# A graph network's running maximum: run-ins from other partitions added by one-hot products, and the last slab in quarters

### What does this kernel compute?

```python
def _L1_gnn_ref(h, weight, bias, src, dst, rel):
    hw = jnp.einsum('ni,rio->rno', h, weight)
    msg = hw[rel, src] + bias[rel]
    agg = jax.ops.segment_max(msg, dst, num_segments=n)
    in_deg = jax.ops.segment_sum(jnp.ones((msg.shape[0],), dtype=jnp.int32), dst, num_segments=n)
    agg = jnp.where((in_deg > 0)[:, None], agg, 0.0)
    out = hw[-1] + agg + bias[-1]
    return jax.nn.relu(out)
...
h = jnp.maximum(_layernorm(x, axis=-1), 0.0)
x = x + _L1_gnn_ref(h, L1_gnn_weight, L1_gnn_bias, src, dst, edge_type_8)
```

### What does the change do?

What a run brings in from other partitions no longer goes through DRAM. `describe_edges` stores the last place of every node; `running_maximum` reads that list back onto all partitions and compares it with the place at which the partition's run-in ends, which makes a one-hot column for each node. A product of these columns with a column of ones tells which nodes have a run-in, early in the stage. After the join, products of the columns with the brought-in maxima spread them over the nodes in PSUM, and VectorE takes the maximum of each fetched tile and its spread tile. The last slab waits for its gathers, and is stored, in quarters of four edges. `finish` is merged into `running_maximum`.

```diff
 def describe_edges
...
+            sp.wait_ge(node_step.sem, PLACE_STEP)
+            sp.dma_start(dram["places"], place_f[:]).then_inc(kept, 16)
+            sp.wait_ge(kept, 16)
...
 def running_maximum, gpsimd
...
+                    landed = last_gathered[j // QUARTER] if s == LAST_SLAB else gathered[slot]
...
-            for slot in range(2):
-                pool.wait_ge(written[slot], 16 * (SLABS // 2))
-            pool.wait_ge(consts, CONSTS)
-            where = bass.IndirectOffsetOnAxis(ap=mem["run_in_end"][:, 0:1], axis=0)
-            nc.gpsimd.indirect_dma_start(out=fixed[:], out_offset=None, in_=dram["maxima"], in_offset=where,
-                                         bounds_check=NO_EDGE_ROW, oob_is_err=False).then_inc(fix_read, 16)
-            pool.wait_ge(join_step, JOINED)
-            nc.gpsimd.indirect_dma_start(out=dram["maxima"], out_offset=where, in_=fixed[:], in_offset=None,
-                                         bounds_check=NO_EDGE_ROW, oob_is_err=False).then_inc(fix_written, 16)
-            pool.wait_ge(fix_written, 16)
+            pool.wait_ge(zero_out, 16)
+            pool.wait_ge(written[0], 16 * (SLABS // 2))
+            pool.wait_ge(written[1], 16 * (SLABS // 2 - 1))
+            pool.wait_ge(last_written, 64)
+            for k in range(TILES):
+                nc.gpsimd.indirect_dma_start(
+                    out=result[:, k, :], out_offset=None, in_=dram["maxima"],
+                    in_offset=bass.IndirectOffsetOnAxis(ap=mem["node_place"][:, k:k + 1], axis=0)).then_inc(fetched[k // BATCH], 16)
...
 vector
...
                 for j in range(SLAB):
+                    if final and j % QUARTER == 0:
+                        dve.wait_ge(last_gathered[j // QUARTER], 16 * QUARTER)
...
             for slot in range(2):
                 maxima(0, slot, False)
-            with dve.Fori(1, SLABS // 2) as pair:
+            dve.wait_ge(places_in, 16)
+            v.tensor_scalar(ends_here[:], ends_here[:], mem["run_in_end"][:, 0:1], None, ALU.is_equal).then_inc(hot, 1)
+            dve.wait_ge(counted, 1)
+            v.tensor_scalar(no_run_in[:], psum[:, 0, 0:TILES], -1.0, 3.0e38, ALU.add, ALU.mult).then_inc(counted_read, 1)
+
+            with dve.Fori(1, SLABS // 2 - 1) as pair:
                 for slot in range(2):
                     maxima(pair, slot, True)
...
+            maxima(SLABS // 2 - 1, 0, True)
+            maxima(SLABS // 2 - 1, 1, True, final=True)
...
             v.tensor_tensor_scan(joined[:, 1:P + 1], keep[:], last[:], LOWEST, ALU.min, ALU.max).then_inc(join_step, 1)
             dve.wait_ge(join_turned, 3)
-            dve.wait_ge(fix_read, 16)
-            v.tensor_tensor(fixed[:], fixed[:], psum[:, 2, 0:FEAT], ALU.max).then_inc(join_step, 1)
+            v.tensor_copy(brought[:], psum[:, 2, 0:FEAT]).then_inc(join_step, 1)
+
+            for b in range(BATCHES):
+                tiles = slice(b * BATCH, (b + 1) * BATCH)
+                dve.wait_ge(fetched[b], 16 * BATCH)
+                for k in range(b * BATCH, (b + 1) * BATCH):
+                    dve.wait_ge(spread_done, k // 4 + 1)
+                    ins = v.scalar_tensor_tensor(out=result[:, k, :], in0=psum[:, 3 + k // 4 % SPREAD_BANKS, k % 4 * P:(k % 4 + 1) * P],
+                                                 scalar=no_run_in[:, k:k + 1], in1=result[:, k, :], op0=ALU.add, op1=ALU.max)
+                    ins.then_inc(taken, 1)
+                dve.wait_ge(taken, (b + 1) * BATCH)
...
 tensor
...
+            pe.wait_ge(hot, 1)
+            for k in range(TILES):
+                mm_ = mm(psum[:, 0, k:k + 1], ends_here[:, k * P:(k + 1) * P], ones[:], start=True, stop=True)
+            mm_.then_inc(counted, 1)
...
+            pe.wait_ge(join_step, 6)
+            for g, tiles in enumerate(groups()):
+                if g >= SPREAD_BANKS:
+                    pe.wait_ge(taken, 4 * (g - SPREAD_BANKS + 1))
+                for i, k in enumerate(tiles):
+                    mm_ = mm(psum[:, 3 + g % SPREAD_BANKS, i * P:(i + 1) * P], ends_here[:, k * P:(k + 1) * P], brought[:],
+                             start=True, stop=True)
+                mm_.then_inc(spread_done, 1)
...
 sync
...
+            places = dram["places"].rearrange("a c -> (a c)").unsqueeze(0)[:, :ROWS]
+            sp.dma_start(ends_here[:], places.broadcast_to([P, ROWS])).then_inc(places_in, 16)
...
+            for q in range(4):
+                sp.wait_ge(step, LAST_SLAB * SLAB + (q + 1) * QUARTER)
+                sp.dma_start(maxima[:, LAST_SLAB, q * QUARTER * FEAT:(q + 1) * QUARTER * FEAT],
+                             best[:, 1, q * QUARTER:(q + 1) * QUARTER, :].rearrange("p c f -> p (c f)")).then_inc(last_written, 16)
...
```

More of the change, by code:

```diff
@@ L579, in describe_edges @@
         slab_row = sb("slab_of_last_edge", [1, WINDOWS], I32)
+        kept = sem("places_kept")
         keys_in, iotas = sem("keys_again_in"), sem("iotas")
@@ L1534, in running_maximum @@
 def running_maximum(nc, mem, dram):
+    BATCH = 7
+    BATCHES = TILES // BATCH
+    QUARTER = SLAB // 4
     with ExitStack() as ctx:
@@ L1551, in running_maximum @@
         joined = sb("joined", [P, P + 1], F32)
-        fixed = sb("run_in_maxima", [P, FEAT], F32)
+        brought = sb("brought_in", [P, FEAT], F32)
+        ends_here = sb("run_in_ends_here", [P, ROWS], F32)
+        ones = sb("ones_column", [P, 1], F32)
+        no_run_in = sb("no_run_in_of_node", [P, TILES], F32)
+        result = sb("node_maxima", [P, TILES, FEAT], F32)
+        self_bias = sb("self_bias", [P, FEAT], F32)
         slot_read = [sem("gathered_read_0"), sem("gathered_read_1")]
         gathered = [sem("gathered_0"), sem("gathered_1")]
+        last_gathered = [sem(f"last_slab_gathered_{q}") for q in range(4)]
         consts = sem("max_constants")
@@ L1557, in running_maximum @@
         written = [sem("best_written_0"), sem("best_written_1")]
+        last_written = sem("last_slab_written")
         zero_out = sem("zero_row_out")
-        fix_read, fix_written = sem("run_in_read"), sem("run_in_written")
         join_step, join_turned = sem("join_step"), sem("join_turned")
-        psum, ident, h, w, base = mem["psum"], mem["ident"], mem["h"], mem["weight"], mem["base"]
-        self_bias = sb("self_bias", [P, FEAT], F32)
         self_bias_in, self_done, self_biased = sem("self_bias_in"), sem("self_done"), sem("self_biased")
-        CONSTS, JOINED = 5, 6
+        places_in, hot, counted = sem("places_in"), sem("ends_compared"), sem("run_ins_counted")
+        counted_read = sem("run_ins_read")
+        spread_done, taken = sem("run_in_spread"), sem("run_in_taken")
+        fetched = [sem(f"maxima_fetched_{n}") for n in range(BATCHES)]
+        out_step, out_done = Count(sem("finish_step")), sem("out_done")
+        psum, ident, h, w = mem["psum"], mem["ident"], mem["h"], mem["weight"]
+        x1, base = mem["x1"], mem["base"]
+        CONSTS = 5
+        LAST_SLAB = SLABS - 1
+        SPREAD_BANKS = 5
         block = ctx.enter_context(nc.Block())
@@ L1575, in _ @@
                     edge = s * SLAB + j
+                    landed = last_gathered[j // QUARTER] if s == LAST_SLAB else gathered[slot]
                     nc.gpsimd.indirect_dma_start(
                         out=rows[:, slot, j, :], out_offset=None, in_=dram["table"],
-                        in_offset=bass.IndirectOffsetOnAxis(ap=mem["table_index"][:, edge:edge + 1], axis=0)).then_inc(gathered[slot], 16)
-            for slot in range(2):
-                pool.wait_ge(written[slot], 16 * (SLABS // 2))
-            pool.wait_ge(consts, CONSTS)
-            where = bass.IndirectOffsetOnAxis(ap=mem["run_in_end"][:, 0:1], axis=0)
-            nc.gpsimd.indirect_dma_start(out=fixed[:], out_offset=None, in_=dram["maxima"], in_offset=where,
-                                         bounds_check=NO_EDGE_ROW, oob_is_err=False).then_inc(fix_read, 16)
-            pool.wait_ge(join_step, JOINED)
-            nc.gpsimd.indirect_dma_start(out=dram["maxima"], out_offset=where, in_=fixed[:], in_offset=None,
-                                         bounds_check=NO_EDGE_ROW, oob_is_err=False).then_inc(fix_written, 16)
-            pool.wait_ge(fix_written, 16)
+                        in_offset=bass.IndirectOffsetOnAxis(ap=mem["table_index"][:, edge:edge + 1], axis=0)).then_inc(landed, 16)
+            pool.wait_ge(zero_out, 16)
[6 more added lines that the diff above has]
+                    in_offset=bass.IndirectOffsetOnAxis(ap=mem["node_place"][:, k:k + 1], axis=0)).then_inc(fetched[k // BATCH], 16)
         @block.vector
@@ L1594, in _ @@
             v.memset(best[:, 1, SLAB - 1, :], LOWEST).then_inc(consts, 1)
-            v.memset(joined[:, 0:1], LOWEST).then_inc(consts, 1)
+            v.memset(joined[:, 0:1], 0.0).then_inc(consts, 1)
             v.memset(zero_row[:], 0.0).then_inc(consts, 1)
             v.memset(spread[:], 1.0).then_inc(consts, 1)
-            v.memset(fixed[:], 0.0).then_inc(consts, 1)
```

(67 more changed lines are left out.)

### What did one profiled run look like?

The page is one execution under the profiler, slowest core; times in us unless marked ns, Lnnn a source line. Parts: engine busy times, 40 slices in busy tenths (PEclk is TensorE's granted clock), DMA queues, the critical chain, the costliest instruction groups (busy, mean ns, idle before and its releaser), DMA issues. The chain is left out here.

```text
span 5933.1 us, 31226 instructions
## 1 busy us (share of the span) xinstructions
PE 2149.2 (36%) x9792; PEld 1092.0 (18%) x9792; DVE 1892.6 (32%) x3515; ACT 362.5 (6%) x562; POOL 3075.5 (52%) x3203
## 2 busy tenths in 40 slices
PE   0113532302233546789999999800000000000000
PEld 0113531101111222344444444400000000000000
DVE  9999962100000001122111122522322222232232
ACT  0100001100000000012111122100000000000000
POOL 0005777777777777700000000077777777777776
PEclk9655556656666777999999999955555555555555
DMA  9400000101111323446777766433333333333332
GB/s 413 186 0 18 0 0 22 44 0 47 51 54 58 105 90 116 131 110 200 247 233 237 233 219 220 189 101 101 101 108 101 101 106 103 101 102 108 101 101 92
DMA packets 511498, 689.85 MB, mean 116 GB/s; under 512 B 107429, under 2 KB 450726, under 8 KB 498198
## 3 DMA queue, kind: packets, MB, share of 16 engines
q1 hardware_dynamic: 409398, 581.66, 28.5%
q0 software_dynamic: 101984, 106.70, 6.9%
HBM read 470.95 MB, written 217.20 MB: 116 GB/s over the span
## 5 line engine op out<-in xcount | busy, mean ns | idle before, releaser
L1576 POOL DMA_INDIRECT gathered<-scratch_table,table_index x1568 | 1489.9, 950 | 1818.4 <-ACTq L1537 1318.0
L121 POOL DMA_INDIRECT scratch_counts<-cells x1568 | 1528.1, 975 | 512.6 <-issue 508.9
L1619 DVE SCALAR_TENSOR_TENSOR best<-best,cap_slots,gathered 128x128 f32<-128x128 f32 x1568 | 554.9, 354 | 1376.3 <-DMA gathered<-scratch_table,table_index 1324.1
L1151 PE MATMUL banks<-counts_window,m_parts 128*128 128x512 f16 (+1 forms) x2548 | 584.0, 393 | 873.3 <-DMA counts_window<-scratch_counts 853.9
L1044 PE MATMUL banks<-counts_window,m_parts 128*128 128x512 f16 (+1 forms) x3822 | 798.1, 368 | 5.4 <-DMA counts_window<-scratch_counts 3.8
L1655 PE MATMUL banks<-identity,all_through_spread 128*128 128x128 f32 x1 | 0.4, 448 | 1986.6 <-DVE all_through_spread L1630 1986.6
L1425 DVE SCALAR_TENSOR_TENSOR difference<-banks,packed,gate_r 128x512 f32<-128x512 f32 (+1 forms) x65 | 46.8, 720 | 1765.9 <-ACT gate_z L1281 1765.8
L1151 PEld LDWEIGHTS banks<-counts_window,m_parts 128*128 128x128 f16 x2548 | 251.9, 103 | 1200.8 <-issue 923.1
L1044 PEld LDWEIGHTS banks<-counts_window,m_parts 128*128 128x128 f16 x3822 | 363.1, 98 | 435.4 <-issue 38.8
L1655 PEld LDWEIGHTS banks<-identity,all_through_spread 128*128 128x128 f32 x1 | 0.2, 183 | 1986.7 <-issue 1986.7
L593 POOL IOTA iota_row<- 128x128 f32 x1 | 0.2, 242 | 481.4 <-POOLq L357 481.4
(11 more groups left out here) (241 smaller groups left out, 1859.0 us busy)
## 6 DMA issues: line engine op xcount, KB each, us to landing
counts_window<-scratch_counts SPq DMA_DIRECT2D x48, 3200.0 KB, 11.6
counts_window<-scratch_counts SPq DMA_DIRECT2D x48, 3072.0 KB, 11.3
scratch_maxima<-best SPq DMA_DIRECT2D x98, 1024.0 KB, 4.0
scratch_counts<-zeros SPq DMA_DIRECT2D x13, 6272.0 KB, 51.1
counts_window<-scratch_counts SPq DMA_DIRECT2D x55, 512.0 KB, 5.9
scratch_counts<-cells POOLq DMA_INDIRECT x1568
scratch_table<-counts_window SPq DMA_DIRECT2D x49, 512.0 KB, 2.6
gathered<-scratch_table,table_index POOLq DMA_INDIRECT x1568
```

The lines of the kernel that those rows point to most:

```text
L121: nc.gpsimd.indirect_dma_start(out=dram["counts"], out_offset=bass.IndirectOffsetOnAxis(ap=indices[:, s, j:j + 1], axis=0), in_=counts[:, ...
L1151: last = mm(bank, source[:, k, i, :], counts[:, at_, :width], start=(is_first and n == 0 and i == 0), stop=(is_last and n == len(places) - ...
L1576: nc.gpsimd.indirect_dma_start(out=rows[:, slot, j, :], out_offset=None, in_=dram["table"], in_offset=bass.IndirectOffsetOnAxis(ap=mem["ta ...
L1619: v.scalar_tensor_tensor(out=best[:, slot, j, :], in0=before, scalar=cap_slots[:, slot, j:j + 1], in1=rows[:, slot, j, :], op0=ALU.min, op ...
```

### How long did it take before?

| | |
|---|---|
| median of 3 executions | 5935.37 us (5934.02 to 5936.37) |
| the profiled execution | 5934.81 us |
| its span in the profile | 5933.1 us |
| GpSimd busy | 3075.5 us (52%) |
| TensorE busy | 2149.2 us (36%) |
| VectorE busy | 1892.6 us (32%) |
| 1568 gathers of message rows (GpSimd) | 1489.9 us, 950 ns each |
| 1568 running maxima (VectorE) | 554.9 us, 354 ns each |

### Did it help?

The kernel needs nearly the same time, 0.17% less.

The changed kernel takes 5925.55 us (median, 5920.42 to 5929.08), the one before, timed beside it, 5935.17 us (5931.53 to 5940.03): 9.6 us less, ratio 0.9983, 95% interval 0.9977 to 0.999. The spans of the two profiled executions are 5924.9 and 5933.1 us, 8.2 us apart.

| stretch of GpSimd's issues | before, us | after, us | difference |
|---|---|---|---|
| start of the first gather | 3847.94 | 3848.19 | +0.25 |
| first to last gather start | 1989.32 | 1992.06 | +2.74 |
| last gather to first fetch | 24.59 | 7.00 | -17.59 |
| first to last fetch start | 62.39 | 66.92 | +4.53 |
| last fetch start to the end of the last pass | 5.44 | 7.34 | +1.90 |

What follows compares the result with a forecast made beforehand. The prediction took the tail to hang on GpSimd, from its last gather to the first fetch. Sum: 5935.4 - 17.5 (tail) + 2.7 (last batch) + 2.0 (compare) = 5922.6 us; predicted 5922.5, between 5918.5 and 5927.5.

Steps and rivals of the forecast that it cites:

- the 0.2% that was held a little likelier than not: Whole kernel: faster by over 0.2% was given chance 0.55, within 0.2% 0.43, slower 0.02.
- The shorter tail: From last gather's landing to first fetch of node rows: about 4.6 us in place of 22.07, so 17.5 us earlier.
- The additions in the last batch: Last output batch: seven 128x128 tiles added ahead of its three operations, at 0.39 us each, cost 2.7 us.
- The compare: Early in the stage, VectorE compares 6272 columns in one instruction, 4 to 7 us; 2 us charged for GpSimd's held-up issue.
- The six earlier batches hide theirs under the fetches: Output batches before the last: their seven added tiles each run under GpSimd's fetches and add nothing to the sum.
- The 49 count products: Behind the compare, early in the stage: they fit into VectorE's slack and add nothing to the sum.

### Why was the prediction right in direction and too high in gain?

The forecast was 5922.5 us, between 5918.5 and 5927.5: 17.5 us saved in the tail and 4.7 us of new costs, a gain of 12.8 us. The measured time is 5925.55 us and the gain 9.6 us (8.2 between the profiled executions). The time lies in the range, but the gain is 0.17%, on the other side of the 0.2% that was held a little likelier than not.

**The main cause.** GpSimd's way from its last gather to its first fetch of node rows has shrunk from 24.59 to 7.00 us, because the round trip through DRAM is gone and only a quarter of the last slab is left to finish behind the last landing. Of these 17.6 us, 9.2 are given back: GpSimd loses 2.7 beside the new compare and 4.5 in its train of 49 fetches, and VectorE adds 1.9 in the last output batch.

**The shorter tail: right.** The forecast put the first fetch 4.6 us behind the last landing, and 17.5 us were to be gained; it came 4.34 us behind. With the last slab whole again the distance was 10.83 us, and in the kernel before 22.07: the quarters hold 6.5 us of the gain, the dropped round trip 11.2. Some 2.4 of the 11.2 seem to be a pause of GpSimd that fell into the round trip, which the forecast didn't know of.

**The additions in the last batch: right, 0.8 us high.** Seven maxima out of PSUM were put at 2.7 us, by the maxima of the stream, each of which waits for the one before; these don't wait for one another, and took 1.90.

**The compare: right in kind, 0.7 us low.** It was put at 4 to 7 us of VectorE, with 2 us charged for a gather issue that it would hold up. The estimate doesn't follow from the row it names (49 times 0.29 us would be 14), and the compare took 3.49 us. The gather issued 0.01 us after its start took 3.60 in place of 0.94: 2.7 us. That these two costs came to 4.6 us together, where 4.7 were forecast, is luck: one was too high by what the other was too low. Done in 49 pieces the compare takes 10.02 us and GpSimd loses 0.2, so what costs is one long instruction, and not the work of VectorE. The Trainium skill ("SBUF — State Buffer", section "SBUF: two separate sides") says that while VectorE runs in a mode that uses two ports, GpSimd is locked out of the port pair that the two share and can't write the descriptors of a DMA that it issues. This trace agrees as far as it goes: the issue ended 0.12 us after the compare did, though no row says in which mode the compare ran.

**"The six earlier batches hide theirs under the fetches": this step failed.** VectorE did hide its time there, as it waited 4.9 us for data before most batches. But the fetches are issued by GpSimd, and GpSimd's issues paced them. Pushed back by 1.93 us of additions, the wide instructions of each batch now run when two fetches begin, where one was caught before, and the train from the first fetch to the last grew from 62.39 to 66.92 us. Of these 4.5 us, which the forecast put at nothing, 3.3 are stretched fetches (5.8 us over 0.94 in twelve of them, after 2.5 in six) and 1.2 a pause. Three runs show what stretches the fetches. With the additions left out the train took 63.78 us, with one stretched fetch in the batch. With the three instructions of a batch cut to 128 columns and the additions left in, no fetch was over 1.03 us and the train took 61.41 us. With both the batches and the compare in pieces, the train took 61.46 us, and the kernel gained 17.6 us over the one before (5922.81 beside 5940.39 us), where the change as it stands gained 9.6 on another chip. The same section of the Trainium skill says that a VectorE instruction with two inputs in SBUF shuts out a GpSimd operation that reads SBUF. The rows agree for the two additions of 896 columns, 1.09 us each: a fetch that begins 0.3 to 0.6 us inside one ends 0.82 us after it. They agree also in that the seven maxima with one input in PSUM stretch none. Not every overlap shuts a fetch out: the one issued 0.01 us after such an addition in the kernel before took 0.94 us, and so did the one issued 0.70 us ahead of one in the changed kernel.

**Left open.** 1.2 of the train's 4.5 us lie behind its first fetch, where GpSimd pauses for 1.51 us in place of 0.30. Sixteen further waits ahead of that fetch didn't move the pause. In every trace such a pause comes once in 112 issues of GpSimd's gathers, and by this count it falls behind the first fetch after the change and ahead of the dropped write-back before it. What makes it, and whether one issue more or less would move it, isn't shown.

**What was rightly left out of the sum.** The 49 count products hold VectorE for 21.22 us, and it still waited 4.73 us for gathers one slab later; with that wait taken out of the stream, the gathers gained 2.5 us, no more than the compare's own stretch.

### What carries over to other kernels?

Where GpSimd's indirect DMAs pace a stage, VectorE's work beside them is not free merely because VectorE has idle time: ask how long each single instruction is, and when it runs against the start of an issue. Cutting wide instructions to 128 columns shortened the train of fetches by 5.5 us here, though it cost VectorE more time (1.50 us for what took 1.09). And when a tail is shortened, look at what the work moved into the next stretch does to the engine that paces that stretch.

### What did the runs show of the hardware that wasn't expected?

- An indirect DMA's issue (0.94 us) that began 0.05 to 0.60 us inside a VectorE instruction of 896 columns ended 0.82 us after that; one that began at most 0.04 us behind its start took 0.94 to 0.95. So the phase decides beside these instructions: one stretched fetch in a batch without the additions, two with them.
- A compare of 6272 columns (3.49 us) held up even an issue that had begun 0.1 us before it, which took 3.70 us and ended 0.12 us after it (in the run with the output batches in narrow pieces). Under 49 back-to-back compares of 128 columns (10.02 us) the issues beside them took 1.06 us at most.
- GpSimd pauses about 2 us once in 112 issues (142.3 us of gathers), thirteen times in every trace (26.75 us in all before the change, 26.91 after). What makes it isn't shown.
